# A mixture-of-experts layer beside linear-feature attention: earlier routing, scatters in eights, and the shared experts' second product with the weights stationary

**Trace summary.** One profiled execution on the slowest core, in us unless ns is written; L12 is line 12 of the kernel. 1 busy time (PEld: TensorE's weight loads), 2 busy tenths in 40 slices (PEclk: granted clock), 3 DMA queues, 4 the chain that ended last, 5 costly groups with the idle time before them and its releaser, 6 DMA issues.

```text
span 1213.8 us, 18390 instructions
## 1 busy us (share of the span) xinstructions
PE 1150.0 (95%) x6564; PEld 727.3 (60%) x6564; DVE 831.8 (69%) x1562; ACT 750.3 (62%) x1385; POOL 392.2 (32%) x436
## 2 busy tenths in 40 slices
PE   4899949979998999999999999999999999999996
PEld 3788839979985545555554555555455555545542
DVE  6642213235637888888889888888988888898870
ACT  4544416635546767666676666667666666766676
POOL 0055565020006543514324351432435043243000
PEclk8799979989999999999999999999999999999998
DMA  9011133555433212020211203021111202112000
GB/s 335 5 41 38 42 102 113 165 142 150 141 104 80 55 39 53 20 75 11 58 37 35 52 18 77 11 58 36 35 44 28 75 11 58 37 35 51 9 6 5
DMA packets 73866, 75.36 MB, mean 62 GB/s; under 512 B 25248, under 2 KB 58912, under 8 KB 73264
## 3 DMA queue, kind: packets, MB, share of 16 engines
q1 hardware_dynamic: 69680, 65.80, 19.7%
q0 software_dynamic: 4096, 8.40, 2.4%
HBM read 30.06 MB, written 18.35 MB: 40 GB/s over the span
## 4 chain that ended last, share of the span: by engine, by line
PE 63%; DVE 6%; issue 1%; ACT 0%; POOLq 0%; POOL 0%; DVEq 0%; ACTq 0%
PE ps L1377 22%; PE ps L1389 20%; PE ps L1034 18%; DVE neg_half L1101 4%; PE ps L1055 1%; DVE acc L1448 1%; PE ps L1063 1%; PE ps L1060 0%; DVE pre L1130 0%; PE ps L1048 0%; DVE pv_sb L1453 0%; ACT prob L1417 0%; DVE attn L1144 0%; DVE r_sum L1139 0%; POOLq L779 0%
## 5 line engine op out<-in xcount | busy, mean ns | idle before, releaser
L1101 DVE TENSOR_REDUCE neg_half<-ps 128x1 f32<-128x512 f32 x1024 | 647.2, 684 | 177.9 <-PE ps L1034 169.9
L1417 ACT ACTIVATE prob<-ps 128x512 f32<-128x512 f32 x1024 | 545.1, 598 | 210.9 <-PE ps L1377 191.5
L1377 PE MATMUL ps<-q_raw,k_mask 128*128 128x512 f32 x1024 | 431.7, 427 | 4.1 <-ACTq L1410 3.9
L1034 PE MATMUL ps<-k_raw,q_mask 128*128 128x512 f32 x1024 | 412.8, 403 | 9.1 <-DMA q_mask<-raw 6.3
L1377 PEld LDWEIGHTS ps<-q_raw,k_mask 128*128 128x128 f32 x1024 | 191.7, 188 | 231.5 <-ACT prob L1417 160.4
L1389 PE MATMUL ps<-prob,v_st 128*32 128x512 f32 x2048 | 272.8, 604 | 2.5 <-issue 1.2
L1034 PEld LDWEIGHTS ps<-k_raw,q_mask 128*128 128x128 f32 x1024 | 193.8, 189 | 50.6 <-DVE neg_half L1101 14.5
L594 ACT ACTIVATE hidden<-ps,w 128x512 f32<-128x512 f32 x92 | 62.9, 688 | 83.6 <-PE ps L503 77.2
L1331 POOL TENSOR_TENSOR result<-attn,acc 128x256 f32<-128x256 f32 x16 | 11.8, 734 | 293.6 <-DVE attn L1144 157.8
L520 PEld LDWEIGHTS ps<-w,hidden 128*128 128x128 f32 x736 | 95.3, 193 | 6.2
L520 PE MATMUL ps<-w,hidden 128*128 128x128 f32 x736 | 97.5, 276 | 0.0
(11 more groups left out here) (145 smaller groups left out, 1011.7 us busy)
## 6 DMA issues: line engine op xcount, KB each, us to landing
w<-in_w SPq DMA_DIRECT2D x23, 322.0 KB, 3.9
k_mask<-k_raw SPq DMA_DIRECT2D x64, 96.0 KB
slots<-zero SPq DMA_DIRECT2D x4, 1472.0 KB, 11.0
w_raw<-in_w SPq DMA_DIRECT2D x23, 256.0 KB, 2.8
x_tok<-slots SPq DMA_DIRECT2D x23, 256.0 KB, 3.2
answers<-y_tok SPq DMA_DIRECT2D x23, 256.0 KB, 2.3
k_raw<-raw SPq DMA_DIRECT2D x16, 256.0 KB
q_mask<-raw SPq DMA_DIRECT2D x64, 64.0 KB
```

The lines of the kernel that those rows point to most:

```text
L1034: nc.tensor.matmul(max_bank(par, k, lone_bank)[:, :], q_mask[par][:, j, qt * P:(qt + 1) * P], k_raw[par][:, kh * CH:(kh + 1) * CH], start= ...
L1101: nc.vector.tensor_reduce(out=neg_half[par][:, qt, j, kh:kh + 1], in_=max_bank(par, k, lone_bank)[:, :], axis=AX.X, op=ALU.max, negate=True)\
L1377: nc.tensor.matmul(score_bank(n, par, s)[:, :], k_mask[par][:, j, kt * P:(kt + 1) * P], q_raw[par][:, qh * CH:(qh + 1) * CH], start=True, ...
L1417: nc.scalar.activation(prob[s // J % 2][:, j, :], score_bank(n, par, s)[:, :], ACT.Exp, scale=SCALE)\
```

**Timings so far.**

| what | value |
|---|---|
| time before, median of 3 runs | 1215.17 us (1215.11 to 1217.58) |
| the profiled execution's own time | 1215.84 us |
| its span, from the first to the last instruction | 1213.8 us |
| PE busy | 1150.0 us, 95% of the span |
| DVE, ACT, POOL busy | 831.8, 750.3, 392.2 us |
| prologue, up to the barrier | 0 to 46.4 us |
| shared units, up to the last `up` of unit 7 | 46.4 to 158.6 us |
| scatters, first issue to the load that follows the last | 62.84 to 173.31 us |
| first routed block's transposes on PE | 176.03 us |

**Computes.**

```python
xn = _layernorm(x, axis=-1)
s = attention(xn)                      # 16 heads of 8, plus a 3-tap convolution of v
h_s = experts_mlp(xn, g_shared, W1_s, b1_s, W2_s, b2_s).sum(axis=-2)   # 2 experts, 128 -> 512 -> 128, gelu
scores = sigmoid(xn @ centroids)       # 8 per token
gpk, i_topk = top_k(scores, 2)
gk = gpk / scores.sum(axis=-1, keepdims=True)
h_r = (gk[..., None] * routed_experts(xn)[i_topk]).sum(axis=-2)
g = silu(xn + h_s + h_r)
out = x + s * g
```

**Modification.** In the prologue DVE's `low_parts(b - 1)` is moved from between the statistics of batch b to behind the eight `acc` tiles of batch b. The transposes, the rounding and the remainder of `xr_all` are left out for the last batch; they are made in the experts stage (`rest` on PE behind step 6 of unit 1, ACT one step later, DVE at the start of unit 2). The logits wait for each half of `xnT` by itself. ACT gets one more wait, for its own `xr_all`, ahead of the last tanh.

In the experts stage the count stands one step earlier (`COUNT_AT` 3), the list of experts by block is made behind the token rows instead of ahead of them, and `placed` is signalled once for each choice k. POOL scatters all tiles of the first choice, then all of the second, and waits after every eight. The convolution's batches are in units 3, 4, 5 and 7. `down` of a shared unit is one matmul with `w2` stationary and 512 tokens moving; its sum has channels on the partitions, so once a unit ACT copies it out of PSUM (into `lying`, which lies in `y_tok[0]`), PE transposes it back into the same bank (`stand`, four transposes, behind step 3 of the next unit), and DVE's `output` waits for that one step later than before. The routed units are as they were, but for the last `stand`, which falls in unit 8.

```diff
@@ -191,8 +191,6 @@
                 own_steps.did(last)
-                if b > 0:
-                    low_parts(b - 1)
                 own_steps.settle(apart=True)
@@ -218,6 +216,8 @@
                                             ALU.subtract, ALU.mult).then_inc(xn_ok, 1)
+                if b > 0:
+                    low_parts(b - 1)
                 assert own_steps.n == STEPS
@@ -235,7 +235,6 @@
                                         ALU.subtract).then_inc(w1_lo, 1)
-            low_parts(B - 1)
@@ -254,7 +253,7 @@
                                          ACT.Copy).then_inc(xnT_out, 1)
-                for h in range(2):
+                for h in range(2 if b < B - 1 else 0):
                     act.wait_ge(xrT_full, 2 * b + h + 1)
@@ -262,6 +261,7 @@
                         nc.scalar.activation(ffn["w1h"][:, e, :], w1_in[:, e, :], ACT.Copy).then_inc(w1_hi, 1)
+            act.wait_ge(xr_ok, TILES)
             act.wait_ge(logit_ok, 1)
@@ -290,8 +290,9 @@
-                pe.wait_ge(xnT_out, 2 * b + 2)
                 for t in range(b * BT, (b + 1) * BT):
+                    if t % BT % CT == 0:
+                        pe.wait_ge(xnT_out, 2 * b + t % BT // CT + 1)
                     last = nc.tensor.matmul(logit[:, t * ER:(t + 1) * ER], xnT[:, t * P:(t + 1) * P], cent[:, :],
@@ -303,8 +304,8 @@
     HB = 3
-    COUNT_AT, CONV_AT, TURN_AT = 4, 0, 5
-    CONV_IN = {2: 0, 3: 1, 5: 2, 7: 3}
+    COUNT_AT, CONV_AT, TURN_AT, REST_AT = 3, 0, 5, 6
+    CONV_IN = {3: 0, 4: 1, 5: 2, 7: 3}
     SPARE, DEEP = 2, 3
@@ -323,6 +324,7 @@
         b2_sum = sb("b2_sum", [P, C])
+        lying = y_tok[0][:, :, :].rearrange("p t c -> p (t c)")
         v_rows, lepe = ffn["v_rows"], ffn["lepe"]
@@ -394,6 +401,10 @@
             return [(u, q) for u in range(UNITS) for q in range(of(u))]
+
+        def rest_of(h):
+
+            return slice(NTOK - T + h * CH, NTOK - T + (h + 1) * CH)
@@ -450,14 +461,13 @@
         def _(pool):
-            pool.wait_ge(placed, 1)
-            for t in range(TILES):
-                for k in range(TOPK):
+            for k in range(TOPK):
+                pool.wait_ge(placed, k + 1)
+                for t in range(TILES):
                     nc.gpsimd.indirect_dma_start(out=io["slots"], out_offset=bass.IndirectOffsetOnAxis(
...
                       .then_inc(moved_in[k], 16)
-                if t % 2 == 1:
-                    for k in range(TOPK):
+                    if t % 8 == 7:
                         pool.wait_ge(moved_in[k], 16 * (t + 1))
@@ -516,10 +526,22 @@
                 pe.wait_ge(gelu_ok, n + 1)
+                if u < SHARED:
+                    nc.tensor.matmul(bank[:, :], w2, hidden[n % HB][:, :], start=q == 0, stop=q == of(u) - 1)\
+                      .then_inc(down_ok, 1)
+                    return
                 for t in range(CT):
...
                 last.then_inc(down_ok, 1)
+
+            def stand(u):
+
+                pe.wait_ge(lying_ok, u + 1)
+                for t in range(CT):
+                    last = nc.tensor.transpose(y_ps[u % 2][:, t * P:(t + 1) * P], lying[:, t * P:(t + 1) * P],
+                                               ident[:, :])
+                last.then_inc(stood_full, 1)
@@ -529,9 +551,18 @@
+            def rest():
+
+                pe.wait_ge(placed, 1)
+                for h in range(2):
+                    for t in range(CT):
+                        last = nc.tensor.transpose(aux[h][:, t * P:(t + 1) * P],
+                                                   ffn["xr_all"][:, TILES - BT + h * CT + t, :], ident[:, :])
+                    last.then_inc(rest_full, 1)
+
             def v_product(b):
                 if b == 0:
-                    pe.wait_ge(placed, 1)
+                    pe.wait_ge(rest_ok, 2)
                 if b > 0:
@@ -555,6 +586,10 @@
                         count()
+                    if u == 1 and q == REST_AT:
+                        rest()
+                    if 1 <= u <= SHARED and q == LAG + 1:
+                        stand(u - 1)
                     if batch_at(u, q, CONV_AT) is not None:
@@ -593,6 +628,16 @@
                   .then_inc(gelu_ok, 1)
+                if u == 1 and q == REST_AT + 1:
+                    for h in range(2):
+                        act.wait_ge(rest_full, h + 1)
+                        nc.scalar.activation(ffn["xrh"][:, rest_of(h)], aux[h][:, :], ACT.Copy,
+                                             scale=ffn["gains"][:, 0:1]).then_inc(rest_hi, 1)
+                if 1 <= u <= SHARED and q == LAG:
+                    act.wait_ge(down_ok, hids_before(u))
+                    if u > 1:
+                        act.wait_ge(stood_full, u - 1)
+                    nc.scalar.activation(lying[:, :], y_ps[(u - 1) % 2][:, :], ACT.Copy).then_inc(lying_ok, 1)
                 if batch_at(u, q, CONV_AT + 1) is not None:
@@ -650,15 +695,6 @@
             step(nc.vector.tensor_tensor_scan(blocks_upto[:, :], blocks[:, :], nil[:, 0:ER], 0.0, ALU.add, ALU.add))
-            step(nc.vector.tensor_tensor(past[:, :, :],
...
-            step(nc.vector.reduce_sum(which[:, :], past[:, :, :], axis=AX.X))
-            step(nc.vector.tensor_scalar(keep["expert"][:, :], which[:, :], float(ER - 1), None, ALU.min))
-            dve.sem_inc(listed, 1)
@@ -675,7 +711,16 @@
                 step(nc.vector.tensor_copy(keep["slot"][:, k, :], slot_f[k][:, :]))
-            dve.sem_inc(placed, 1)
+                dve.sem_inc(placed, 1)
+            step(nc.vector.tensor_tensor(past[:, :, :],
...
+            step(nc.vector.reduce_sum(which[:, :], past[:, :, :], axis=AX.X))
+            step(nc.vector.tensor_scalar(keep["expert"][:, :], which[:, :], float(ER - 1), None, ALU.min))
+            dve.sem_inc(listed, 1)
@@ -691,7 +736,10 @@
             def output(u):
-                dve.wait_ge(down_ok, hids_before(u + 1))
+                if u < SHARED:
+                    dve.wait_ge(stood_full, u + 1)
+                else:
+                    dve.wait_ge(down_ok, hids_before(u + 1))
                 y = y_ps[u % 2][:, :].rearrange("p (t c) -> p t c", c=C)
@@ -737,11 +785,17 @@
             for u, q in steps():
+                if (u, q) == (2, 0):
+                    for h in range(2):
+                        dve.wait_ge(rest_hi, h + 1)
+                        nc.vector.scalar_tensor_tensor(ffn["xrl"][:, rest_of(h)], aux[h][:, :], ffn["gains"][:, 0:1],
+                                                       ffn["xrh"][:, rest_of(h)].bitcast(F32),
+                                                       ALU.mult, ALU.subtract).then_inc(rest_ok, 1)
                 if batch_at(u, q, CONV_AT + 2) is not None:
...
                     take_turned(CONV_IN[u])
-                if q == LAG and u > 0:
+                if q == (LAG if u > SHARED else LAG + 1) and u > 0:
                     output(u - 1)
```

More of the change, by code:

```diff
@@ L102, in prologue @@
         w1_in = sb("w1_in", [P, ES, HID])
-        gains = sb("gains", [P, 2])
+        gains = ffn["gains"]
         cent = sb("cent", [P, ER])
@@ L376, in experts @@
         v_full = sem("f_v_full")
+        rest_full = sem("f_rest_full")
+        rest_hi = sem("f_rest_hi")
+        rest_ok = sem("f_rest_ok")
+        lying_ok = sem("f_lying_ok")
+        stood_full = sem("f_stood_full")
         v_ok = sem("f_v_ok")
@@ L652, in _ @@
             step(nc.vector.tensor_tensor_scan(blocks_upto[:, :], blocks[:, :], nil[:, 0:ER], 0.0, ALU.add, ALU.add))
-            step(nc.vector.tensor_tensor(past[:, :, :],
-                                         ffn["places"][:, :].rearrange("p (k a) -> p k a", a=1)
-                                         .broadcast_to([P, ROUTED, ER]),
-                                         blocks_upto[:, :].rearrange("p (a e) -> p a e", a=1)
-                                         .broadcast_to([P, ROUTED, ER]),
-                                         ALU.is_ge))
-            step(nc.vector.reduce_sum(which[:, :], past[:, :, :], axis=AX.X))
-            step(nc.vector.tensor_scalar(keep["expert"][:, :], which[:, :], float(ER - 1), None, ALU.min))
-            dve.sem_inc(listed, 1)
             step(nc.vector.tensor_tensor(moved[:, :], blocks_upto[:, :], blocks[:, :], ALU.subtract))
@@ L677, in _ @@
                 step(nc.vector.tensor_copy(keep["slot"][:, k, :], slot_f[k][:, :]))
-            dve.sem_inc(placed, 1)
+                dve.sem_inc(placed, 1)
+            step(nc.vector.tensor_tensor(past[:, :, :],
+                                         ffn["places"][:, :].rearrange("p (k a) -> p k a", a=1)
+                                         .broadcast_to([P, ROUTED, ER]),
+                                         blocks_upto[:, :].rearrange("p (a e) -> p a e", a=1)
+                                         .broadcast_to([P, ROUTED, ER]),
+                                         ALU.is_ge))
+            step(nc.vector.reduce_sum(which[:, :], past[:, :, :], axis=AX.X))
```

(4 more changed lines are left out.)

**Outcome.** Faster: a run takes 1.5% less time than it did.

The changed kernel takes **1198.98 us** (median of 4 runs, 1197.96 to 1199.75) where the kernel before takes 1215.57 (1215.11 to 1217.58) beside it: a ratio of 0.985, 95% interval 0.9834 to 0.9866. The forecast was 1198.0. The profiled execution took 1197.96 us with a span of 1195.8, 18.0 under the span of before.

The account below looks back on a forecast made before the run. PE bounds the shared units, the later scatter chain their end; with the gap closed, PE's 158.35 + 4.6 + 0.7 = 163.65 puts the second routed step 17.3 us sooner: 1198.0 us, own bounds 1194 to 1201, range up to 1204.5.

Parts of the forecast that it names:

- The bound: First routed block: PE's 17.43 us gap closes, PE's own work becomes the bound, reaching the block at 158.35.
- The prologue: Before the experts stage: batch 3's tiles at 33.1, tanh 7.4 behind them, stage begins at 41.45 instead of 46.40.
- Routing: Stage start to first scatter: 3.2 us saved, first scatter 13.2 after the beginning, at 54.65.
- Scatters: POOL, first scatter to the load behind the last: eight of sixteen waits go, 8 x 1.72 = 13.8 off 110.5, leaving 96.7.
- PE's shared units: PE's 112.2 us there grow by 4.7: +0.6 count, +1.0 `rest`, +4.9 seven `stand`s, -1.8 cheaper `down`.
- rival (b): `down` becomes much cheaper, 0.07 a step beyond the forecast 0.03, so the scatters bind: 1193.9 us; chance 6%.
- rival (c): `stand` waits for a whole gelu of ACT, 0.69 more eight times, 5.5 us in all: 1203.5 us; chance 8%.
- The hand-over and the sum: Block's transposes to second routed step: 4.6 plus 0.7 for the last `stand`; step at 163.65, 17.3 us sooner.
- The clearing: POOL's clearing of the attention's tiles begins with PE at the block; costed at nothing, as PE's unit 8 covers it.
- (a): Eights don't drain faster: POOL's waits grow by what their number shrinks, a gap of 9.5 stays: 1207.7 us; chance 12%.
- (d): The prologue doesn't shorten, because ACT and not DVE paces the batches: 4.1 less gain, 1202.0 us; chance 7%.
- (e): POOL chokes on eight scatters, standing inside an issue when descriptors don't fit the queue: at full price 1249 us; chance 5%.

Follow-up runs that it names:

- the sixteens: The changed kernel with POOL waiting after every sixteen scatters instead of eight: 1258.32 us, ratio 1.0337.
- the run that cleared early: The changed kernel with POOL's three memsets of rows sharing no memory with the experts moved ahead of its wait for the last shared product: 1196.86 us, ratio 0.9834.

**Why the prediction was right, and where it was not.**

- **The bound** (gap closes, PE becomes the bound) was right, with 156.75 for 158.35. The experiment meant to show it from the scatters' side, the sixteens, could not, since it broke something else.
- **The prologue**: 41.80 for 41.45. The tiles came 0.6 sooner than I said (32.48 for 33.1), the tanh 8.4 behind them for 7.4: the table load stood exposed, as forecast, and the logits took 3.58 us at the lower of the two clock levels (0.50 granted) where I took the middle. The rule that the prediction names from the Trainium skill ("TensorE: Matmul & The Clock Gate", Part 4) would have chosen that end; the trace agrees for these logits and not for batch 0's, which ran behind the same transposes at 1.00 (the window from 14 to 18).
- **Routing**: 13.3 us from the stage's start to the first scatter for 13.2.
- **Scatters**: 95.2 us for 96.7 (150.37 less 55.13), with errors on both sides. The term "8 x 1.72" took all of a pause to be a landing. It was a landing and two waits, and without the second each of the seven pauses left is about 0.5 shorter; two of them are longer again (2.29 and 2.53).
- **PE's shared units**: 115.0 us (156.75 less 41.80) for 116.9. A step lost 0.03, as the value product had it; rival (b) is out with it. The 0.27 that I had estimated from the pairs' rule of the Trainium skill (same page, "Back-to-back issue gap") did not come. `stand` was mis-sized: 0.44 of PE with no wait, for 0.7, so 1.8 us in seven; rival (c) is out.
- **The hand-over and the sum**: from the block's transposes to the second routed step 4.23 us, where the sum had 4.6 and 0.7. The 0.7 of the last `stand` did not belong there: it comes at 165.68, behind that step. So the step came 2.7 us sooner than forecast and 20.0 sooner than before, not 17.3; behind it 2.0 were lost, where the sum had nothing. That 1198.0 lies so near 1198.98 is in part luck, two errors of opposite sign.
- **The clearing, "I cost that at nothing"**, is the step that failed. The cover, unit 8 on PE, hides POOL's work but not a DVE cast that shares the time with a memset: 0.7 us in the traces by the run that cleared early. The Trainium skill ("SBUF — State Buffer", section "Who interferes with whom") says that a DVE cast can take, in a two-port mode, the pair of ports that DVE shares with GpSimd, and that whichever of the two issues first then blocks the other for its whole instruction; 0.22 against 1.47 us, and a cast that ends 0.08 us behind the memset, agree.
- **Rivals**: (a) fell, the pauses did not grow. (d) fell. (e) had a limit on eights in the right place but the wrong engine: POOL's issues stay at 1.01 us on average (0.99 before) while PE's signals go late. I gave it 5%. With seven matmuls a step this change would have been no gain, and with sixteens it would have lost 3.4%.
- **What the sum missed** is that its parts don't add. I costed the new second product as 3.1 us on PE's side against nothing (seven `stand`s of 0.7 less 1.8 for the steps). Beside early routing and fours it comes out 2 us slower (1203.75 against 1201.61, intervals that overlap), but the traces don't put that on PE, which waits for the load in both (7.14 and 5.03 us): POOL's pauses are 25.24 us in all against 23.01, two of them long ones of the kind shown at the end. Beside eights it is what keeps PE's signals in time, worth 19.3 us. The total was right because all three parts were in it; that the eights needed the third the prediction did not see, and there it had luck.

**What to carry to other kernels.**

When POOL scatters beside a stage in which PE feeds ACT, look at the time from a product's recorded end to its consumer's start, not only at POOL's gaps: a wait by "remote" there is a signal that comes late. Longer bursts are safe only as far as that time stays flat, and the same work in fewer, wider matmuls moves the limit. And take a change with several parts apart in pairs before pricing the parts: here one part was worth some 2, -2, 2 or 19 us, depending on the other two (the three small ones are about what these runs can just tell from nothing).

**What the runs showed that I had not expected.**

PE's signals late by up to 3.8 us (eights, eleven matmuls, routing as before), 9.6 (the same, early routing), 9.6 (eights, seven), 12.8 (eights, eleven with `w2` stationary) and 33 us (sixteens, five), and by no more than 0.84 in any run with five a step and eights or with fours.

The two long pauses of the changed kernel each have one load of code beside them. The DMA queues of after (packets, MB, share of 16 engines) from 65.5 to 67.9 us, where the pause was 2.29, then from 136 to 139.2, where it was 2.53:

```profile
q0 software_dynamic: 32, 0.07, 8.7%
q8 instruction: 1, 0.02, 2.5%
```
```profile
q0 software_dynamic: 59, 0.11, 10.7%
q8 instruction: 1, 0.02, 2.4%
```

An ordinary pause, from 77.9 to 79.5, has scatters alone in its window. The fourteen traces together say more: of their 126 pauses 14 are over 0.3 us longer than the usual 1.53 (one wait) or 2.02 (two), at most by 1.75, and all 14 have a load of code that starts within 0.7 us of the pause's start; of the other 112 only one has. That the code load delays the landing is argued from this and not tried.
